# Attention stages of a vision tower: four stack buffers in place of two, and eight maxima rows in place of thirty-two

## The chip, the cores and the metric

The kernel runs as one launch on one NeuronCore of a Trainium2 chip. The metric is the device time in microseconds (us). The engines are TensorE (PE, with its weight loads as PEld), VectorE (DVE), ScalarE (ACT), GpSimd (POOL) and SyncE (SP, which here issues nearly all DMAs).

## The reference

Four layers over 4 sequences of 512 tokens (513 with a class token), width 256, 16 heads of 16. Three of the layers have softmax attention; the core of one is

```python
qkv = jnp.einsum('bysd,ed->byse', x, w_qkv) + b_qkv
logits = jnp.einsum('bhqd,bhkd->bhqk', q, k) / math.sqrt(HEAD_DIM)
attn = jax.nn.softmax(logits, axis=-1)
vals = jnp.einsum('bhqk,bhkd->bhqd', attn, v)
```

The second of them rotates queries and keys and adds an ALiBi term, `min(k - q, 0)` times a slope of the head, to the logits; the third shares key heads. Between them lie a linear attention, an attention within segments, and feed-forward layers with experts. Layer norm comes before each, the residual is added after.

## The kernel before

The program is a row of stages with a barrier of all engines between them. `stage_attn` runs three times: first with 512 keys (`k0` = 1, the class token isn't there yet), then with 513 keys and ALiBi ("the alibi stage"), then with 513 keys. For 513 the last key row is an odd one (`over`).

A stage works on 16 units (`NU`) of 4 heads. Queries and keys lie in HBM as stacks (`q_stacks`, `k_stacks`): each float32 value is split into three bf16 parts, and six pairings of the parts make 96 rows (`R0`). In SBUF a unit has a tile `QS` and a tile `KS` of 128 partitions. Rows 0 to 95 come by DMA. Of the other 32 rows, the last 8 carry the negated row maximum of each query in two bf16 parts (in `QS`) and a one-hot pattern per head (in `KS`), so that the second product comes out with the maximum subtracted; the 24 between are zero.

Each unit takes two passes. Pass 1 (L802, L796) multiplies 120 rows to get the logits in a PSUM `slot` of which there are two, and DVE reduces each to maxima (L934, in the alibi stage L930 with a bias `G1` that POOL makes at L1066). Then DVE brings the maxima together ("mm"), PE transposes them (L816, L813), and DVE and ACT copy the 32 rows into `QS` ("mt", L706 and L1028). Pass 2 (L859, in tile `S2`) multiplies all 128 rows, ACT takes the exponential (L1023), and PE multiplies with the values (L778, L774).

The units overlap. `steps` writes an order by hand: step u does pass 1 of unit u + 1, pass 2 of unit u, and the output of unit u - 1 (ACT copies it out at L1010, PE turns it at L823, DVE divides at L968 and frees the PSUM slots, PE turns it back at L834). `plan` lists the items of a step; all engines walk the same list. Steps 1 to 14 are seven turns of a loop (`Fori`) with two steps in its body; steps -1, 0, 15 and 16 stand alone.

There are two `QS` and two `KS` buffers. SP's `load` issues the stacks of a unit when the buffer's former unit has made its last pass-2 product, and the values when an earlier output has been copied out:

```python
if again:
    e.wait_ge(s2_ready, (2 * i + r - 1) * N2)
for dst, src in ((QS, QSD), (KS, KSD)):
    e.dma_start(dst[r][0:R0, :, :], ...).then_inc(loaded[r], 16)
```

PE waits for `loaded` ahead of the first product of pass 1 (L790, seen at L802). At the head of a stage DVE clears tiles, clears the 32 rows of both `QS` (L884) and copies the pattern `hot` into both `KS` (L885, which raises `own`); PE waits for `own`, and with an odd key row SP does too, before its first load. In the alibi stage SP first issues the tables `D1`, `D2`, `slopes`, `slopes_over` and `DL`, and POOL waits for all five.

`x_slots`, 10 MB in HBM, is zeroed by one DMA from a tile of zeros, issued before a norm stage (L2640, `clear_slots`); the linear stage that follows loads its `mask` on the same queue (L1114), and its DVE waits for the mask first of all (L1202).

Of the kernel before, what the change touches and what calls it, by code (L numbers as in the profile page):

```python
# [19 lines left out]
BF16 = mybir.dt.bfloat16  # L20
# [6 lines left out]
P = 128  # L27
# [52 lines left out]
def build(nc, a, out):  # L80
    ctx = ExitStack()
    with ctx:
# [23 lines left out]
        zero = sb("zero", [P, D])  # L106
# [454 lines left out]
        def stage_attn(k0, alibi):  # L561
# [47 lines left out]
            M = st.sb("M", [P, NQ, RA // GH, GH])  # L609
            m1 = st.sb("m1", [P, NQ, GH], BF16)  # L610
            ML = st.sb("ML", [P, RA // GH, GH])
# [21 lines left out]
            loaded = [st.sem(f"loaded{r}") for r in range(2)]  # L633
# [9 lines left out]
            hot_ready = st.sem("hot_ready")  # L643
            own = st.sem("own")
# [14 lines left out]
            def steps(e, step):  # L659

                step(-1, 1, -1, slots_before(-1, False), True, False, False)
                step(0, 0, 0, slots_before(0, False), True, True, False)
# [3 lines left out]
                step(NU - 1, 1, NU // 2 - 1, slots_before(NU - 1, False), False, True, True)  # L666
                step(NU, 0, NU // 2, slots_before(NU, False), False, False, True)

# [34 lines left out]
            def maxima_rows(copy, r, ps, i0, i1):  # L703

                q0, q1 = QP[i0][0], sum(QP[i1 - 1])
                return copy(QS[r][R0:R1, :, q0:q1], ps[0:RA, 0:q1 - q0].rearrange("p (o t) -> p o t", o=1)  # L706
                            .to_broadcast([RA, GH, q1 - q0]))

            with nc.Block() as block:
                @block.sync  # L710
                def _(e):
                    e.dma_start(hot[R0:R1, :, :], a["hot"]).then_inc(hot_ready, 16)
                    e.dma_start(over_rows[:, :], a["over_rows"]).then_inc(hot_ready, 16)
                    if alibi:
                        e.dma_start(D1[:, :], a["alibi_q"]).then_inc(tables_in, 16)
                        e.dma_start(D2[:, :], a["alibi_k"]).then_inc(tables_in, 16)
                        e.dma_start(slopes[:, :], a["slopes"]).then_inc(tables_in, 16)
                        e.dma_start(slopes_over[:, :], a["slopes_over"]).then_inc(tables_in, 16)
                        e.dma_start(DL[:, :], a["alibi_over"]).then_inc(tables_in, 16)
                    def load(i, r, again):  # L720
                        if again:
                            e.wait_ge(s2_ready, (2 * i + r - 1) * N2)
                        for dst, src in ((QS, QSD), (KS, KSD)):
                            e.dma_start(dst[r][0:R0, :, :], src.rearrange(
                                "m b s (d g j) t -> (m b) (s d) g j t", d=HD, j=GH)[i, :, r]).then_inc(loaded[r], 16)
                        if again:
                            e.wait_ge(ou_ready, 2 * i + r + 1)
# [9 lines left out]

                    if over:
# [2131 lines left out]
```

## Time and profile before

| | |
|---|---|
| time, median of 3 runs | 3645.64 us (3639.68 to 3648.52) |
| profiled execution | 3655.7 us |
| its span, first to last instruction | 3653.7 us |
| mean granted clock of TensorE | 0.823 |
| PE busy | 2571.3 us (70%) |
| DVE busy | 1893.5 us (52%) |
| ACT busy | 1025.2 us (28%) |
| POOL busy | 546.9 us (15%) |

Busy time is that of the whole span; stages have different limits. The granted clock is a share of 2.4 GHz, of which 0.5 stands for 1.2 GHz. In rows, `out<-in` names the tiles without their buffer number, and a bracket at the end is the time that the engine stood idle before it and what ended that.

### The profile page before, as it was taken

The numbers are of one execution on the slowest core, as the hardware profiler recorded it, in microseconds if no ns is written. First come the engines' busy times: TensorE is split into PE (matmuls) and PEld (weight loads), VectorE is DVE, ScalarE is ACT, GpSimd is POOL, SyncE is SP. The second block draws the span as 40 slices with busy tenths as digits, with TensorE's granted clock in tenths as the row PEclk, the third lists the DMA queues.
The fourth block names the chain that finished last, engine by engine and source line by source line (L and its number), as shares of the span: only waits on it lengthen the run. The fifth ranks groups of instructions, "written<-read, shape, count | busy, mean of one in ns | idle before, by whom it ended". The sixth has DMA issues, their size and how long they took to land. (4 is left out here: it accounts for less than half of the span.)

```text
span 3653.7 us, 50380 instructions
## 1 busy us (share of the span) xinstructions
PE 2571.3 (70%) x13164; PEld 1455.8 (40%) x13165; DVE 1893.5 (52%) x5124; ACT 1025.2 (28%) x1897; POOL 546.9 (15%) x494
## 2 busy tenths in 40 slices
PE   5577777767528477777799995636594547877787
PEld 3233334554325133333366664424362323333355
DVE  2566644532235577777555553894122436666543
ACT  2244542211111133333322211112131214444343
POOL 0000000140130343342200000333204000000111
PEclk9699987878759677767799997865797768898898
DMA  8411213022237311010000002001212551111000
GB/s 223 105 47 48 54 36 112 25 64 72 64 112 144 76 36 35 24 35 26 33 1 1 0 1 93 0 0 34 75 55 57 119 119 35 35 46 35 12 0 23
DMA packets 155524, 192.69 MB, mean 53 GB/s; under 512 B 19574, under 2 KB 138022, under 8 KB 154374
## 3 DMA queue, kind: packets, MB, share of 16 engines
q1 hardware_dynamic: 129606, 162.85, 17.1%
q0 software_dynamic: 13824, 16.93, 1.7%
q10 hardware_dynamic: 11968, 11.54, 0.9%
q8 instruction: 42, 0.69, 0.1%
q14 instruction: 84, 0.69, 0.1%
HBM read 108.21 MB, written 82.96 MB: 52 GB/s over the span
## 5 line engine op out<-in xcount | busy, mean ns | idle before, releaser
L1023 ACT ACTIVATE stage_E<-stage_S 128x513 f32<-128x513 f32 x800 | 470.4, 600 | 721.7 <-PE stage_S L859 370.3
L802 PE MATMUL stage_slot<-stage_KS,stage_QS 120*128 120x256 bf16 (+2 forms) x1280 | 427.9, 352 | 300.7 <-DMA stage_KS<-k_stacks 126.7
L934 DVE TENSOR_REDUCE stage_mx<-stage_slot 128x1 f32<-128x512 f32 (+2 forms) x768 | 362.5, 510 | 147.5 <-PE stage_slot L802 138.0
L802 PEld LDWEIGHTS stage_slot<-stage_KS,stage_QS 120*128 120x128 bf16 x1280 | 127.0, 103 | 632.4 <-DVE stage_mx L934 206.8
L859 PE MATMUL stage_S<-stage_QS,stage_KS 128*128 128x257 bf16 (+1 forms) x1536 | 329.1, 307 | 18.2 <-ACT stage_E L1023 14.0
L778 PE MATMUL stage_AV<-stage_E,stage_VG 128*32 128x257 f32 (+1 forms) x3072 | 290.4, 468 | 15.7 <-ACT stage_E L1023 13.4
L2185 PE MATMUL stage_gu<-stage_xT,FW 128*128 128x342 f32 x816 | 254.2, 455 | 0.0
L930 DVE CUSTOM_DVE_ANT_0 stage_scr<-stage_slot,stage_G 128x257 f32<-128x257 f32 (+1 forms) x512 | 205.5, 423 | 91.1 <-PE stage_slot L802 80.2
L859 PEld LDWEIGHTS stage_S<-stage_QS,stage_KS 128*128 128x128 bf16 x1536 | 136.6, 106 | 117.9 <-ACT stage_E L1023 52.3
L2185 PEld LDWEIGHTS stage_gu<-stage_xT,FW 128*128 128x128 f32 x816 | 155.1, 192 | 68.0 <-issue 2.6
L298 PE MATMUL stage_tr<-ident,stage_ln_xn 114*128 114x114 f32 x144 | 32.9, 406 | 208.7 <-DVE stage_ln_xn L223 208.7
L1066 POOL TENSOR_SCALAR stage_G<-stage_D,stage_SL 128x969 f32<-128x969 f32 x64 | 173.7, 2713 | 15.2 <-POOL stage_G L1066 9.4
L429 PE MATMUL stage_pv<-ATW,stage_xb 128*114 128x512 f32 (+1 forms) x240 | 127.7, 668 | 59.7 <-DVE stage_vs L499 59.7
L994 DVE SCALAR_TENSOR_TENSOR stage_S<-stage_D,stage_SL,stage_S 128x513 f32<-128x513 f32 (+3 forms) x256 | 140.0, 553 | 45.1 <-PE stage_S L859 41.8
L2202 PE MATMUL stage_py<-FW,stage_h 128*114 128x256 f32 x612 | 149.5, 380 | 10.7 <-DVE stage_ya L2353 10.7
L2012 PE MATMUL stage_bk<-FW,stage_hT 128*128 x416 | 113.3, 411 | 56.3 <-issue 39.2
L359 POOL TENSOR_TENSOR H<-H,stage_tmp 114x256 f32 x72 | 52.4, 727 | 611.4 <-DVE stage_tmp L348 607.2
L2365 DVE TENSOR_TENSOR stage_h<-stage_sg,stage_gu 128x342 f32<-128x342 f32 x102 | 52.1, 510 | 174.7 <-ACT stage_sg L2254 169.4
L2055 POOL DMA_INDIRECT stage_XN<-y_slots,stage_pos x72 | 82.9, 1152 | 390.9 <-DMA y_slots<-stage_ys 369.5
L1985 PE MATMUL stage_bk<-FW,stage_xT 128*128 x352 | 137.9, 542 | 4.6 <-issue 3.7
L2254 ACT ACTIVATE stage_sg<-stage_gu 128x342 f32<-128x342 f32 x102 | 46.6, 457 | 296.9 <-PE stage_gu L2185 296.8
L437 PE MATMUL stage_pq<-XT,ATW 128*128 x384 | 101.4, 415 | 40.2 <-ACTq L464 28.9
(293 smaller groups left out, 3991.8 us busy)
## 6 DMA issues: line engine op xcount, KB each, us to landing
q_stacks<-stage_part SPq DMA_DIRECT2D x72, 256.5 KB, 6.5
k_stacks<-stage_part SPq DMA_DIRECT2D x72, 256.5 KB, 7.7
stage_QS<-q_stacks SPq DMA_DIRECT2D x48, 384.8 KB, 4.3
stage_KS<-k_stacks SPq DMA_DIRECT2D x48, 384.8 KB, 5.2
stage_VG<-v_rows SPq DMA_DIRECT2D x48, 256.0 KB
stage_xs<-x_slots SPq DMA_DIRECT2D x44, 256.0 KB, 2.8
y_slots<-stage_ys ACTq DMA_DIRECT2D x44, 256.0 KB, 2.2
v_rows<-stage_vs SPq DMA_DIRECT2D x48, 228.0 KB
```

Source lines behind the costliest of these rows:

```text
L429: m = e.matmul(pv[n % 2][0:qn, :], xb[:, kb, q0:q0 + qn], ATW[:, kb, 512:1024], start=kb == 0, stop=kb == KB - 1)
L778: m = e.matmul(AV[VW * j:VW * j + VW, W0 + h0:W0 + h0 + hw], VG[r][0:cn, c, VW * j:VW * j + VW], E[(r * NC + c) % 2 * GH + j][0:cn, h0:h0 ...
L802: e.matmul(ps[0:qn, 0:hw], QS[r1][0:RP, j, q0:q0 + qn], KS[r1][0:RP, j, h0:h0 + hw], start=True, stop=True).then_inc(slot_ready, 1)
L859: m = e.matmul(tile[0:cn, W0 + h0:W0 + h0 + hw], KS[r][0:R1, j, c0:c0 + cn], QS[r][0:R1, j, h0:h0 + hw], start=True, stop=True)
L930: e.tensor_tensor_reduce(scr[n % 2][0:qn, 0:hw], ps[0:qn, 0:hw], G1[0:qn, j, C0 - q0 + h0:C0 - q0 + h0 + hw], 1.0, -BIG, ALU.add, ALU.max, ...
L934: e.tensor_reduce(mx[0:qn, i, j, h:h + 1], ps[0:qn, 0:hw], AX.X, ALU.max)\
L994: e.scalar_tensor_tensor(out=v, in0=D2[0:cn, C0:C0 + T - c0], scalar=SL[r][0:cn, j:j + 1], in1=v, op0=ALU.mult, op1=ALU.add).then_inc(sa_r ...
L1023: e.activation(E[(r * NC + c) % 2 * GH + j][0:cn, :], S2[(r * N2 + s) % 2][0:cn, W0:W0 + T], ACT.Exp, scale=HD ** -0.5).then_inc(e_ready, 1)
L1066: e.tensor_scalar(G1[:, j, :], D1[:, :], SL[r1][:, j:j + 1], None, ALU.mult)\
L1985: m = e.matmul(o, xT[r][:, kb, g, :], FW1[:, kb, bass.ds(col, GW)], start=kb == 0, stop=kb == KB - 1)
L2185: m = e.matmul(gu[slot][g][:, 0:CW], FW1[:, kb, w0:w0 + P], xT[r][:, kb, :], start=kb == 0, stop=kb == KB - 1)
L2202: m = e.matmul(y, hb[(r * NX + x) % 2][b][:, TP * j:TP * j + TP], FW2[:, x * NHB + b, :], start=b == 0, stop=b == NHB - 1)
```

## The change

In `stage_attn` there are four `QS` and `KS` buffers (`NW`), with a `loaded` semaphore each. The stacks of unit u are loaded when unit u - 4 has made its last pass-2 product, so up to three units ahead; the loop body has four steps, and the loop turns three times. The 24 zero rows are gone: pass 1 multiplies 96 rows, pass 2 multiplies 104, and maxima tiles and copies have 8 rows. No rows of `QS` are cleared; the pattern rows of the four `KS` are copied by ACT, and readers wait for `kh_ready` once. SP issues the first unit's stacks at the head before the tables, and waits for `own` only ahead of the values. `D1` and `D2` lie in `ATW`. The tile of zeros moves into the linear stage: POOL clears it, and SP issues the zeroing of `x_slots` behind the mask's load and waits for it there. The core of the diff:

```diff
             R0 = NSLOT * HD
-            R1 = P
-            RA = R1 - R0
-            RP = R1 - 2 * GH
-            PA = RA // GH - 2
+            RA = 2 * GH
+            R1 = R0 + RA
+            NW = 4
...
-            QS = [st.sb(f"QS{r}", [P, GH, T], BF16) for r in range(2)]
-            KS = [st.sb(f"KS{r}", [P, GH, T], BF16) for r in range(2)]
+            QS = [st.sb(f"QS{w}", [P, GH, T], BF16) for w in range(NW)]
+            KS = [st.sb(f"KS{w}", [P, GH, T], BF16) for w in range(NW)]
...
-                D1 = st.sb("D1", [P, 2 * T - (T - QCH[-1][0])])
-                D2 = st.sb("D2", [P, 2 * T - (T - QCH[-1][0])])
+                D1, D2 = (ATW[:, kb, 0:T + QCH[-1][0]] for kb in range(KB))
...
-                with e.Fori(0, (NU - 2) // 2) as i:
-                    step(2 * i + 1, 1, i, slots_before(2 * i + 1, True), True, True, True)
-                    step(2 * i + 2, 0, i + 1, slots_before(2 * i + 2, True), True, True, True)
...
+                with e.Fori(0, NU // NW - 1) as i:
+                    for m in range(1, NW + 1):
+                        middle(NW * i + m, m, i)
+                for m in range(1, NW - 1):
+                    middle(NU - NW + m, m, NU // NW - 1)
...
-                        if again:
-                            e.wait_ge(s2_ready, (2 * i + r - 1) * N2)
+                    def load_qk(u, i, r, w):
+                        if isinstance(u, int) and u < NW:
+                            pass
+                        else:
+                            e.wait_ge(s2_ready, (u - NW + 1) * N2)
...
+                    load_qk(0, 0, 0, 0)
+                    if alibi:
+                        e.dma_start(D1[:, :], a["alibi_q"]).then_inc(tables_in, 16)
...
+                    load_qk(1, 0, 1, 1)
                     if over:
                         e.wait_ge(own, 2)
-                    load(0, 0, False)
-                    load(0, 1, False)
-                    with e.Fori(1, NU // 2) as i:
-                        load(i, 0, True)
-                        load(i, 1, True)
+                    load_v(0, 0, 0)
+                    load_v(1, 0, 1)
+                    load_qk(2, 1, 0, 2)
+                    load_qk(3, 1, 1, 3)
+                    with e.Fori(0, NU // NW - 1) as i:
+                        for m in range(NW):
+                            load_v(NW * i + 2 + m, 2 * i + 1 + m // 2, m % 2)
+                            load_qk(NW * i + NW + m, 2 * i + 2 + m // 2, m % 2, m)
...
-                        e.memset(VL[r][:, :], 0.0)
-                        e.memset(QS[r][R0:R1, :, :], 0.0)
-                        e.tensor_copy(KS[r][R0:R1, :, :], hot[R0:R1, :, :].to_broadcast([RA, GH, T])).then_inc(own, 1)
+                        e.memset(VL[r][:, :], 0.0).then_inc(own, 1)
+                    e.wait_ge(hot_ready, 32)
...
+                    e.wait_ge(hot_ready, 32)
+                    for w in range(NW):
+                        e.activation(KS[w][R0:R1, :, :], hot[R0:R1, :, :].to_broadcast([RA, GH, T]), ACT.Copy).then_inc(kh_ready, 1)
...
                     e.dma_start(mask[:, :, :], a["kv_mask"]).then_inc(mask_in, 16)
+                    e.wait_ge(zero_made, 1)
+                    e.dma_start(XSD.rearrange("(n p) d -> p n d", p=P),
+                                zero[:, :].rearrange("p (o d) -> p o d", o=1).to_broadcast([P, MAX_TILES, D])).then_inc(slots_zero, 16)
+                    e.wait_ge(slots_zero, 16)
...
+                    e.memset(zero[:, :], 0.0).then_inc(zero_made, 1)
...
-        stage_load(prefetch_attn(1, "lin"), clear_slots)
+        stage_load(prefetch_attn(1, "lin"))
```

## Rows read from the trace of the kernel before

**Rows 1.** Busy time by stretch: steps 1 to 14 of the three attention stages.

```profile
core 0: us, PE busy (x) PEld busy (x) DVE busy (x) ACT busy (x) POOL busy (x), PEclk, DMA share, GB/s
186.09:498.67 312.58, 241.31 (x1906) 99.06 (x1907) 207.80 (x420) 150.90 (x253) 0.00 (x0) 0.96 0.18 47
1286.07:1770.72 484.65, 367.79 (x2298) 149.64 (x2297) 348.23 (x1358) 165.54 (x266) 177.59 (x96) 0.72 0.11 30
3040.07:3418.51 378.44, 300.12 (x2298) 131.09 (x2299) 241.31 (x658) 160.88 (x266) 0.00 (x0) 0.91 0.15 39
```

**Rows 2.** PE's waits in those stretches, in their order: total us, times, longest.

```profile
PE stage_slot L802 <- DMA stage_KS<-k_stacks: 27.1, 14, 2.4
...
PE stage_slot L802 <- DMA stage_KS<-k_stacks: 13.1, 8, 2.3
...
PE stage_slot L802 <- DMA stage_KS<-k_stacks: 23.5, 14, 2.1
```

**Rows 3.** Timeline of steps 2 and 3, first stage: start, length, what.

```profile
210.09 0.42 DVE L968 TENSOR_TENSOR stage_ON<-stage_slot,stage_rec 114x256 f32<-114x256 f32 x1
...
212.19 0.39 PE L802 MATMUL stage_slot<-stage_KS,stage_QS 120*128 120x512 bf16 x1 [1.77 <-DMA stage_KS<-k_stacks]
...
235.28 0.39 PE L802 MATMUL stage_slot<-stage_KS,stage_QS 120*128 120x512 bf16 x1 [2.03 <-DMA stage_KS<-k_stacks]
```

**Rows 4.** Timeline of a step of the alibi stage, PE's first pass-1 product.

```profile
1425.24 0.61 PE L802 MATMUL stage_slot<-stage_KS,stage_QS 120*128 120x257 bf16 x2 [0.38 <-DVE stage_ON L968]
```

**Rows 5.** Busy time by stretch: one step of the first, last and alibi stage.

```profile
231.22:252.88 21.66, 16.44 (x137) 6.95 (x137) 14.73 (x30) 10.78 (x18) 0.00 (x0) 1.00 0.20 48
3204.09:3228.97 24.88, 19.51 (x165) 8.81 (x164) 17.22 (x47) 11.49 (x19) 0.00 (x0) 1.00 0.13 35
1422.68:1456.60 33.92, 26.47 (x166) 10.45 (x165) 24.86 (x97) 11.82 (x20) 11.73 (x8) 0.70 0.08 21
```

**Rows 6.** Timeline of PE in that step of the last stage.

```profile
3207.23 0.40 PE L802 MATMUL stage_slot<-stage_KS,stage_QS 120*128 120x257 bf16 x2 [1.12 <-DMA stage_KS<-k_stacks]
```

**Rows 7.** Timeline of the heads of the first, alibi and last stage.

```profile
141.98 0.43 SPq L724 DMA_DIRECT2D stage_KS<-k_stacks  x1
...
150.31 0.61 PE L802 MATMUL stage_slot<-stage_KS,stage_QS 120*128 120x512 bf16 x1 [25.00 <-DVE stage_KS L885]
...
1218.48 0.38 POOL L1036 TENSOR_SCALAR stage_slopes<-stage_slopes 128x64 f32<-128x64 f32 x1 [47.34 <-DMA stage_DL<-in_alibi_over]
1218.95 3.08 POOL L1038 TENSOR_SCALAR stage_slopes_over<-stage_slopes_over 128x16 f32<-128x16 f32 x1
...
1220.77 1.16 DVE L885 CAST stage_KS<-stage_hot 32x2052 bf16<-32x2052 f32 x1
...
1229.48 0.43 DVE L930 CUSTOM_DVE_ANT_0 stage_scr<-stage_slot,stage_G 128x257 f32<-128x257 f32 x1 [7.56 <-PE stage_slot L802]
...
2980.94 0.41 SPq L713 DMA_DIRECT2D stage_over_rows<-in_over_rows  x1
...
2990.61 0.43 SPq L724 DMA_DIRECT2D stage_KS<-k_stacks  x1
...
2995.97 0.59 PE L802 MATMUL stage_slot<-stage_KS,stage_QS 120*128 120x257 bf16 x2 [31.24 <-DMA stage_KS<-k_stacks]
```

**Rows 8.** Timeline of the head of the linear stage.

```profile
564.22 3.75 PE L1135 MATMUL stage_pqk<-ATW,stage_xb 128*114 128x512 f32 x4 [3.46 <-POOL stage_xb L1120]
...
576.50 0.69 DVE L1202 TENSOR_TENSOR stage_qk<-stage_pqk,ROWS 114x512 f32<-114x512 f32 x1 [17.19 <-DMA stage_mask<-in_kv_mask]
```

**Rows 9.** DVE's loop in the alibi stage: min/median/max ns, first and last start.

```profile
L663 DVEq COMPARE_BRANCH  x5: 68/68/68, 1418.5 to 1699.8; - x5
L663 DVEq FUSED_REGOPS  x5: 85/85/85, 1421.3 to 1702.6; - x5
```

**Rows 10.** PE's loop of a feed-forward stage, and one turn of it by stretch.

```profile
L2134 PEldq FUSED_REGOPS  x2: 58/61/64, 1823.7 to 1961.9; - x2
...
L2134 PEldq COMPARE_BRANCH  x2: 76/142/208, 1961.6 to 2095.1; - x2
...
1961.60:2095.10 133.50, 127.57 (x514) 90.52 (x513) 71.72 (x213) 28.71 (x50) 3.61 (x2) 1.00 0.00 0
```

More of the change, by code:

```diff
@@ L631, in stage_attn @@
             C0 = QCH[-1][0]
-            loaded = [st.sem(f"loaded{r}") for r in range(2)]
+            loaded = [st.sem(f"loaded{w}") for w in range(NW)]
             v_loaded = [st.sem(f"v_loaded{r}") for r in range(2)]
@@ L701, in plan, with maxima_rows @@
                 return out
[L703 removed]
+            def maxima_rows(copy, w, ps, i0, i1):
                 q0, q1 = QP[i0][0], sum(QP[i1 - 1])
[L706 removed]
+                return copy(QS[w][R0:R1, :, q0:q1], ps[0:RA, 0:q1 - q0].rearrange("p (o t) -> p o t", o=1)
                             .to_broadcast([RA, GH, q1 - q0]))
@@ L711, in _, with load_v @@
                 def _(e):
-                    e.dma_start(hot[R0:R1, :, :], a["hot"]).then_inc(hot_ready, 16)
+                    e.dma_start(hot[R0:R1, :, :], a["hot"][P - R0 - RA:P - R0]).then_inc(hot_ready, 16)
                     e.dma_start(over_rows[:, :], a["over_rows"]).then_inc(hot_ready, 16)
[L714 to L720, printed above, removed]
-                        if again:
-                            e.wait_ge(s2_ready, (2 * i + r - 1) * N2)
-                        for dst, src in ((QS, QSD), (KS, KSD)):
[L724 to L727, printed above, removed]
+                    def load_qk(u, i, r, w):
[3 more added lines that the diff above has]
+                            e.wait_ge(s2_ready, (u - NW + 1) * N2)
+                        for dst, src in ((QS, QSD), (KS, KSD)):
+                            e.dma_start(dst[w][0:R0, :, :], src.rearrange(
+                                "m b s (d g j) t -> (m b) (s d) g j t", d=HD, j=GH)[i, :, r]).then_inc(loaded[w], 16)
+                    def load_v(u, i, r):
+                        if not (isinstance(u, int) and u < 2):
+                            e.wait_ge(ou_ready, u + 1)
                         v = VD.rearrange("m b t c -> (m b) t c")
@@ L752, in _, with step @@
                     e.wait_ge(own, 2)
-                    def step(u, r, pair, n0, do1, do2, do3):
+                    def step(u, r, pair, w, quad, n0, do1, do2, do3):
                         n = 0
                         r1 = 1 - r
-                        pair1 = pair + (1 if r else 0)
+                        w1 = (w + 1) % NW
+                        quad1 = quad + (1 if w == NW - 1 else 0)
                         def next_slot():
@@ L848, in step @@
                                     e.wait_ge(slot_used, 2 + n0)
+                                    if isinstance(u, int) and u == 0:
+                                        e.wait_ge(kh_ready, NW)
                                     e.wait_ge(v_loaded[r], VLD * (pair + 1))
@@ L888, in _, with step @@
                         e.sem_inc(g_used, 1)
-                    def step(u, r, pair, n0, do1, do2, do3):
+                    def step(u, r, pair, w, quad, n0, do1, do2, do3):
                         n = 0
@@ L1002, in _, with step @@
                     e.sem_inc(ou_ready, 2)
-                    def step(u, r, pair, n0, do1, do2, do3):
+                    e.wait_ge(hot_ready, 32)
+                    for w in range(NW):
+                        e.activation(KS[w][R0:R1, :, :], hot[R0:R1, :, :].to_broadcast([RA, GH, T]), ACT.Copy).then_inc(kh_ready, 1)
+                    def step(u, r, pair, w, quad, n0, do1, do2, do3):
                         for c in range(NC):
@@ L1027, in step @@
                             e.wait_ge(slot_ready, n0 + N1 + (4 if do3 else 0))
-                            maxima_rows(lambda out, x: e.activation(out, x, ACT.Copy), 1 - r, slot[1], *MT[1]).then_inc(slot_used, 1)
+                            maxima_rows(lambda out, x: e.activation(out, x, ACT.Copy), (w + 1) % NW, slot[1], *MT[1]).then_inc(slot_used, 1)
                     steps(e, step)
@@ L1040, in _, with step @@
                         e.wait_ge(pool_own, 2)
-                    def step(u, r, pair, n0, do1, do2, do3):
+                    def step(u, r, pair, w, quad, n0, do1, do2, do3):
                         if not (do1 and alibi):
@@ L2664, in _ @@
                 e.memset(eps[:, :], LN_EPS)
-                e.memset(zero[:, :], 0.0)
                 e.memset(MLOW[:, TP:2 * TP], 1.0).then_inc(tables_loaded, 1)
```

61 lines of the change are left out of this document (35 added, 26 removed).

## The prediction

> **What bounds the kernel now.** I read first the busy time of each engine in the three attention stages, over the fourteen steps that repeat in each [rows 1]: 312.58, 484.65 and 378.44 us, 1175.67 of a span of 3653.7. No engine is full in any of them: PE, the busiest, has 241 of 313, 368 of 485 and 300 of 378 us. So a step is bound by its handovers, and the next view is what PE waited for there [rows 2]: in all three the same row, the first product of a unit (L802) waiting for the query and key stacks, 14, 8 and 14 times, 27.1, 13.1 and 23.5 us. The timeline of one step [rows 3] shows that it is a true hole: PE stands 1.77 us before the product at 212.19, while DVE's normalisation that frees its PSUM slot has ended at 210.51. The load can't be early today: its buffer is that of the unit whose last products are made just before the step begins. Single steps with their granted clock come next [rows 5, 6], then the heads of the stages [rows 7], the linear stage [rows 8], and the branches of loops [rows 9, 10].
>
> **Loads three units ahead.** With four buffers the load of unit u + 3 is issued at the start of step u and is needed two steps, some 40 us and more, later; a pair landed 5.4 us after its second issue (2990.61 to 2995.97, [rows 7]). So the wait goes. What is late next is DVE: the product needs a PSUM slot that DVE's normalisation (L968) frees at 210.51, so PE would start at about 210.66 and not 212.19; 0.25 of each wait stays in the stages without alibi. In an alibi step whose load was in time PE still waited 0.38 for that same L968 [rows 4], with PE's handover 0.47. Gain: 27.1 - 14 x 0.25 = 23.6; 13.1 - 8 x 0.47 = 9.3; 23.5 - 14 x 0.25 = 20.0; together **52.9 us**. The alibi stage is the doubtful one, as DVE is busiest there (348 of 485 us); a step of it that was in time took 33.92 us [rows 5], fourteen such are 474.9, which is 9.8 below the 484.65, so I count its waits too. Bounds: nothing there (43.6 in all), or the whole raw 63.7.
>
> **The clock.** In the first stage a step granted 1.00 took 21.66 us with a wait of 2.03 [rows 3, 5]. Without late load and at full clock a step is then 21.66 - 1.78 = 19.88, fourteen of them 278.3; from 312.58 that leaves 34.3, of which 23.6 are the waits and **10.7** the stretches at 1.2 GHz. A mean clock of 0.96 there is 25 us at that level, so one such microsecond costs 0.43. In the last stage the step at full clock took 24.88 with a wait of 1.12, so 24.01 [rows 5, 6]; fourteen are 336.1, so 378.44 - 20.0 - 336.1 = 22.3 us are clock. The waits are the longest idle time that PE has in a step of the first stage, and I take all 10.7 there; in the last, PE also has shorter waits for DVE at each handover, and I take half, **11**. In the alibi stage (clock 0.72) the step that was in time was granted 0.70, no more than the mean, so I take nothing. Bounds: 0 and 33, and in the alibi stage a drift of 0.03 of clock either way, which over 484.65 us is 29 us at 1.2 GHz, 12 us.
>
> **The heads.** Before, DVE zeroes and fills the rows (the cast, L885, ends this work) and PE waits for it; in the two stages with the odd key row SP waits too. That work goes to ACT as four copies of 8 x 2052. The nearest row is ACT's copy of 32 x 1028, 1.02 us; four of twice the length are some 8 us, ended about 11 us after the stage's start, while the first reader comes after a whole first pass, some 16 us after the first product: hidden; without that cover at most 8 us a stage. First stage: pair issued at 141.98, landed at about 147.3, PE began at 150.31: **3.0**. Last stage: issue moves from 2990.61 to right behind the issue at 2980.94, so 2981.9, landing 2987.2 in place of 2995.97: **8.8**. Alibi stage: products would be ready ten us earlier, but DVE's first pass needs POOL's first G1, and POOL waits for the tables, which now queue behind the first pair. That pair is 770 KB, about 3 us by the 5.4 us in which a pair lands; POOL would start at 1221.5 and not 1218.48. Against it POOL's 128 x 16 operation took 3.08 us while the 128 x 64 one before took 0.38; it ended at 1222.03, just behind DVE's cast (1220.77 + 1.16) [rows 7]. That DVE work leaves, so I price it at 0.3. First G1 then ends where it ended before, about 1226, and DVE begins at 1226 and not 1229.48: **3.5**; if the 3.08 is its own time, 0.7.
> The Trainium skill (SBUF — State Buffer, Who interferes with whom) says that DVE and GpSimd share a port pair as an exclusive lock, and the second one blocks until the first has finished; by that rule the 2.8 us do go, and were the 3.08 a fixed cost the sum would be 2.8 less.
>
> **The zeroing of x_slots** moves from before the norm to behind the mask's load in the linear stage. Before, the mask queued behind 10 MB and DVE waited 17.19 us for it, until 576.50, while PE's first products were done at 564.22 + 3.75 [rows 8]. Now it lands first. POOL's memset of 128 x 256 stands ahead of its first copy, at most 0.5 us. DVE starts at about 568.5 but must then keep pace with PE's next product: **7**. Bounds 5 and 8.5. The 10 MB then run in a stage that issues no other transfer.
>
> **Fewer rows, and SP's queue.** Products contract 96 and 104 rows and not 120 and 128, and the maxima copies have 8 partitions and not 32; no row of before has these sizes. One product of 512 columns took 0.39 us [rows 3] and two of 257 together 0.40 [rows 6], so time goes by columns, and these stay, as do the 1024 columns of the maxima copies: 0. As bounds I take 0.05 us x 48 steps either way. SP's queue: each load of values now stands ahead of the next stacks' load, and both are released at the same step start; 0.
>
> **Sum:** 52.9 + 10.7 + 11 + 15.3 + 7 = 97 us. The profiled execution took 3655.7 us (span 3653.7 and 2 around it), so 3559 on its scale; it stands 10 us above the median of 3645.6, and on that scale the forecast is **3549**.
>
> **Rivals.**
> *The longer loop body doesn't stay resident.* Bodies grow from two steps to four. DVE in the alibi stage already pays: from its taken branch to the next instruction 2.8 us, each time [rows 9], with a body of 2 x 97 instructions that work [rows 5], and hidden, as it has nothing to do there. PE pays nothing for a body of 514 matmuls and as many weight loads: 0.3 us [rows 10]. After it has about 4 x 137 to 4 x 166 of each. If that no longer fits, PE stands 2.8 us at two taken branches in each of three stages: 17, and with the clock term of a step (10.7 / 14) behind each 22; the time is 3566 to 3571. For it: the size passes what any row shows to fit. Against: by a quarter only.
> The Trainium skill (Runtime: NRT & Kernel Launch, Instruction fetch mechanics) gives the window as two pages of 256 instructions, beyond which a taken branch stalls; for PE the trace disagrees (over 1,000 instructions, 0.3 us, [rows 10]); by the rule the sum would be 17 less.
> *The clock gives nothing back*: falls follow the other handovers instead. 97 - 22 = 75, so 3571. For it: the alibi stage stays at 0.72 with mostly short waits.
> *The wait is only replaced*: the shift in the alibi stage and half of the last is swallowed by DVE's chain; 30 less and no clock: 3600. Against: DVE stood idle in the same hole.
> *The change doesn't do what it says*: stacks still late, as SP stands at the values' load. Only heads and mask remain, 22: 3624. Against: both waits end at the same step start.
> *Slower:* the clock falls in the two plain stages to the alibi stage's level, as PE then waits for DVE at every product instead of once a step. From 0.96 and 0.91 to 0.72 is 150 and 144 us more at 1.2 GHz, at 0.43 126 us. It decides from about 0.81 on, where it has eaten the 75 of the other terms; at 0.72 the time is 3697. Against: the plain stages already have those waits, at 0.96 and 0.91.
>
> **Chances.** Forecast 0.60; loop bodies 0.13; no clock 0.13; replaced 0.05; not done 0.03; slower clock 0.04; a cost I see no row for 0.02. The range reaches up to the third case with a little over, 3592, and down by the upper bounds of the clock (11), of the alibi stage's drift (12) and of the waits (11) to 3515. A measurement tells about 0.3% (11 us) from no change: faster 0.94, same 0.02, slower 0.04.
>
> **What would show it.** Right: no row of L802 waiting for k_stacks in the loops; that product waits about 0.25 for L968; steps of 20, 33 and 25 us; clocks of 1.00 and 0.95 in the plain stages; first products about 6.5 us after the heads' start; L1202 waiting for PE, not for the mask; DVE's first operation of the alibi stage waiting for POOL. Wrong: holes of 2 to 3 us in PE behind each taken branch; a clock no higher than before; a stack load still landing in the step that uses it.

## The result, and the profile after

The changed kernel took 3583.7 us (median of 4 runs, 3579.57 to 3592.91) against 3644.8 us for the kernel before in the same runs: ratio 0.9837, 95% interval 0.9814 to 0.9859, so 61 us faster. The forecast was 97 us faster. The time lies inside the range, and the direction is right, but more than a third of the gain isn't there. The profiled execution took 3579.57 us; in the experiments further down the kernel before took 3630 to 3633 us, so kernels of different runs are compared by their ratios.

The same fourteen steps of each stage, busy time by stretch, beside [rows 1], with the same columns (the clock is the third number from the end), as in all rows of this kind below:

```profile
183.88:465.79 281.91, 234.41 (x1906) 96.01 (x1907) 206.81 (x420) 150.73 (x253) 0.00 (x0) 0.98 0.16 47
1240.29:1725.90 485.61, 390.70 (x2298) 152.00 (x2297) 348.35 (x1358) 165.26 (x267) 176.95 (x96) 0.65 0.10 28
2983.55:3346.20 362.65, 307.28 (x2298) 133.29 (x2299) 241.94 (x658) 160.75 (x266) 0.00 (x0) 0.88 0.13 37
```

The first stage came out almost as forecast (281.9, forecast 278.3). The alibi stage won nothing (485.6 after 484.7) and the last half of its share (362.7, forecast 347.4). In both, the granted clock went down: from 0.72 to 0.65 and from 0.91 to 0.88. PE made the same number of products and was busy 23 us longer in the alibi stage and 7 us longer in the last. One execution is no exact measure of a stretch: a run further down that leaves the code of these stages as it is had 278.9, 491.2 and 360.8 us, whose sum is within 1 us of this one.

What PE waited for in those stretches, first, alibi and last (total us, times, longest), beside [rows 2]:

```profile
PE stage_slot L814 <- DVE stage_ON L983: 2.2, 14, 0.2
...
PE stage_slot L814 <- DVE stage_mx L942: 51.9, 94, 0.9
...
PE stage_slot L814 <- DVE XT L996: 9.2, 14, 0.7
...
PE stage_slot L814 <- DVE stage_ON L983: 2.1, 13, 0.2
```

L814 is the pass-1 product (L802 before), L983 the normalisation (L968 before). No row of these loops waits for a stack any more. The wait behind it is 0.16 us a step in the first stage (forecast 0.25) and 0.39 in the alibi stage (5.4 us in all, forecast 0.47). So the loads did what they should, and the time went elsewhere.

Two steps of the last stage, and one wait of the second, show where. A fall, here and below, is a change of the granted clock from 1.00 to 0.50, and a low stretch is the time until it rises again.

```profile
3012.43:3036.55 24.12, 19.68 (x166) 8.93 (x165) 17.23 (x47) 11.48 (x19) 0.00 (x0) 1.00 0.16 45
3113.01:3141.97 28.96, 25.72 (x166) 10.65 (x165) 17.33 (x47) 11.47 (x20) 0.00 (x0) 0.71 0.13 36
```

```profile
3122.79 0.28 PE L814 MATMUL stage_slot<-stage_KS,stage_QS 96*128 96x256 bf16 x1 [0.67 <-DVE XT L996]
```

A step at full clock took 24.1 us, as forecast (24.01); four of the fourteen took 29 to 30, because the clock fell to 1.2 GHz soon after this wait and stayed there for 17 us. Before, the low stretches of this stage were more (18) and short (at most 6.8 us); after, they are 8, of up to 17 us, and their sum is larger (88.8 us after 71.6). In the alibi stage the low level took 341 us in place of 270.

The heads, first, alibi and last, beside [rows 7]:

```profile
141.67 0.42 SPq L720 DMA_DIRECT2D stage_KS<-k_stacks  x1
...
147.09 1.01 PE L814 MATMUL stage_slot<-stage_KS,stage_QS 96*128 96x512 bf16 x2 [22.37 <-DMA stage_KS<-k_stacks]
...
1167.59 0.30 SPq L711 DMA_DIRECT2D stage_hot<-in_hot  x1
...
1177.83 0.26 POOL L1056 TENSOR_SCALAR stage_slopes_over<-stage_slopes_over 128x16 f32<-128x16 f32 x1
...
1181.98 0.43 DVE L942 CUSTOM_DVE_ANT_0 stage_scr<-stage_slot,stage_G 128x257 f32<-128x257 f32 x1 [13.51 <-POOL stage_G L1084]
...
2932.89 7.31 ACT L1020 ACTIVATE stage_KS<-stage_hot 8x2052 bf16<-8x2052 f32 x4 [22.19 <-DMA stage_over_rows<-in_over_rows]
...
2937.51 0.59 PE L814 MATMUL stage_slot<-stage_KS,stage_QS 96*128 96x257 bf16 x2 [22.26 <-DMA stage_KS<-k_stacks]
```

And the head of the linear stage, beside [rows 8]:

```profile
528.95 0.33 SPq L1134 DMA_DIRECT2D stage_mask<-in_kv_mask  x1
...
534.59 0.69 DVE L1227 TENSOR_TENSOR stage_qk<-stage_pqk,ROWS 114x512 f32<-114x512 f32 x1 [8.74 <-PE stage_pqk L1160]
```

DVE's first operation now waits for PE, not for the mask. Put together from the timelines of both kernels:

| stretch | before | after | forecast | measured |
|---|---|---|---|---|
| first stage's head to its first product | 9.66 | 6.66 | -3.0 | -3.0 |
| its steps 1 to 14 | 312.58 | 281.91 | -34.3 | -30.7 |
| linear stage: mask issued to next residual | 133.19 | 126.72 | -7 | -6.5 |
| alibi head to DVE's first product | 17.32 | 14.39 | -3.5 | -2.9 |
| its steps 1 to 14 | 484.65 | 485.61 | -9.3 | +1.0 |
| last head to its first product | 15.44 | 6.63 | -8.8 | -8.8 |
| its steps 1 to 14 | 378.44 | 362.65 | -31.0 | -15.8 |

The measured column sums to -67; the first and last units of the three stages, outside the fourteen steps, took some 5 us more (why isn't shown), which leaves the 61. The two profiled executions differ by more, 76 us: the other 14 lie in stages that the change leaves alone, and the one before stood 11 us above its median, the one after 4 below. So of the 36 us that are missing, 29 lie in the steps, and 25 of these in the two stages whose clock went down.

PE's loop pays nothing at its end. The row gives min/median/max ns of the branch of PE's sequencer over the three stages, where the shortest are those of the last turns, which don't jump back:

```profile
L664 PEldq COMPARE_BRANCH  x9: 76/211/222, 262.3 to 3294.9; - x9
```

### The profile page after: what moved, and what is told of

Its sections match the earlier page's. It is cut to its first block and busy times, and to the rows that moved or that the text cites. A ratio compares the mean times of both kernels' runs of the same rounds, so it can differ in the third digit from the quotient of the medians.

```text
span 3577.8 us, 49441 instructions
## 1 busy us (share of the span) xinstructions
PE 2592.5 (72%) x13164; PEld 1451.5 (41%) x13165; DVE 1874.4 (52%) x5111; ACT 1045.9 (29%) x1909; POOL 543.4 (15%) x495
## 5 line engine op out<-in xcount | busy, mean ns | idle before, releaser
L814 PE MATMUL stage_slot<-stage_KS,stage_QS 96*128 96x256 bf16 (+2 forms) x1280 | 441.3, 360 | 221.3 <-DVE stage_mx L942 68.7
L814 PEld LDWEIGHTS stage_slot<-stage_KS,stage_QS 96*128 96x128 bf16 x1280 | 128.3, 104 | 569.4 <-DVE stage_mx L942 218.9
L873 PE MATMUL stage_S<-stage_QS,stage_KS 104*128 104x257 bf16 (+1 forms) x1536 | 341.8, 317 | 17.7 <-ACT stage_E L1041 13.6
L790 PE MATMUL stage_AV<-stage_E,stage_VG 128*32 128x257 f32 (+1 forms) x3072 | 298.7, 480 | 14.6 <-ACT stage_E L1041 13.4
L873 PEld LDWEIGHTS stage_S<-stage_QS,stage_KS 104*128 104x128 bf16 x1536 | 141.9, 108 | 126.2 <-ACT stage_E L1041 57.5
L1084 POOL TENSOR_SCALAR stage_G<-ATW,stage_SL 128x969 f32<-128x969 f32 x64 | 173.5, 2711 | 13.3 <-POOL stage_G L1084 9.3
L1009 DVE SCALAR_TENSOR_TENSOR stage_S<-ATW,stage_SL,stage_S 128x513 f32<-128x513 f32 (+3 forms) x256 | 140.0, 553 | 42.1 <-PE stage_S L873 38.8
L2227 PEld LDWEIGHTS stage_py<-FW,stage_h 128*114 128x114 f32 x612 | 107.3, 177 | 51.5 <-DVE stage_ya L2378 12.2
```

What stands on the lines that cost most here:

```text
L790: m = e.matmul(AV[VW * j:VW * j + VW, W0 + h0:W0 + h0 + hw], VG[r][0:cn, c, VW * j:VW * j + VW], E[(r * NC + c) % 2 * GH + j][0:cn, h0:h0 ...
L814: e.matmul(ps[0:qn, 0:hw], QS[w1][0:R0, j, q0:q0 + qn], KS[w1][0:R0, j, h0:h0 + hw], start=True, stop=True).then_inc(slot_ready, 1)
L873: m = e.matmul(tile[0:cn, W0 + h0:W0 + h0 + hw], KS[w][0:R1, j, c0:c0 + cn], QS[w][0:R1, j, h0:h0 + hw], start=True, stop=True)
L1009: e.scalar_tensor_tensor(out=v, in0=D2[0:cn, C0:C0 + T - c0], scalar=SL[r][0:cn, j:j + 1], in1=v, op0=ALU.mult, op1=ALU.add).then_inc(sa_r ...
L1084: e.tensor_scalar(G1[:, j, :], D1[:, :], SL[r1][:, j:j + 1], None, ALU.mult)\
L2227: m = e.matmul(y, hb[(r * NX + x) % 2][b][:, TP * j:TP * j + TP], FW2[:, x * NHB + b, :], start=b == 0, stop=b == NHB - 1)
```

## Experiments

**The loads undone.** First theory: the loads brought the time, and the clock took some of it back once the waits were gone.

```diff
-                            e.wait_ge(s2_ready, (u - NW + 1) * N2)
+                            e.wait_ge(s2_ready, (u - 1) * N2)
```

(and each stack load issued ahead of the values of the same unit, as before)

> One part undone: the changed kernel with its four buffers, but the stacks of a unit issued as late as in the kernel before (when the unit two earlier has made its last pass-2 product). Theory (the time came from the loads, and in the alibi stage and partly in the last the clock took it back): the fourteen steps of the first stage go from 281.9 back to about 312 us, those of the last from 362.7 to about 378, and the alibi stage stays within 5 us of 485.6 while its granted clock rises from 0.65 to about 0.72 because PE stands still more; 3584 + 46, about 3630 us. Rival (the time came from the fewer rows and from the pattern rows that ACT copies): first stage under 290, at most 3600 us. Rival for the alibi stage alone (DVE sets its step, so PE's wait is hidden whatever the clock): 485 us again, but with the clock at 0.65.

Measured: 3672.5 us, ratio 1.0117 (1.0070 to 1.0164), slower than the kernel before. Its steps:

```profile
180.28:508.99 328.71, 260.82 (x1906) 101.18 (x1906) 209.89 (x420) 150.72 (x252) 0.00 (x0) 0.88 0.17 45
1278.01:1779.46 501.45, 404.58 (x2298) 159.24 (x2298) 349.12 (x1358) 165.27 (x266) 178.58 (x96) 0.62 0.11 30
3032.22:3438.75 406.53, 344.02 (x2298) 142.42 (x2299) 242.32 (x658) 160.70 (x266) 0.00 (x0) 0.74 0.14 37
```

None of the three theories had this. The waits for the stacks were back at 26.9, 13.0 and 17.2 us, no longer than in [rows 2], yet the steps took 16, 17 and 28 us more than before, at 0.88, 0.62 and 0.74 in place of 0.96, 0.72 and 0.91. So something else in the change lowers the clock, and the loads are worth more than the whole result.

**One wait shortened.** In the run of the changed kernel seven falls of eight in the last stage stood within 3 us behind the wait for L996.

```diff
+                    if s == GH + 4 and do3 and not alibi:
+                        out.append(("o2",))
...
-                    if s == (GH if alibi else GH + 3) and do3:
+                    if s == GH and do3 and alibi:
```

> One wait taken from the changed kernel in the two stages without alibi: the turning back of an output (L846, L852) stands just ahead of a pass-2 product instead of just ahead of a pass-1 product, so that PE has a product to make while DVE copies the outputs out (the wait for L996, 7.9 us in the first stage and 9.2 us in the last). Theory (in the last stage the clock now falls behind this wait, 7 falls of 8, and that gave back what the loads had brought): the falls go with the wait, clock from 0.88 to 0.97 or more, the last stage's steps from 362.7 to about 330 us, the first stage's from 281.9 to about 272; 3584 - 42, about 3542 us. Rival (the clock goes by the work done, not by the waits): clock still 0.88, only the waits themselves go, 362.7 to about 354 and 281.9 to about 274; about 3567 us. Second rival: DVE or the exponentials on ACT are late next and nothing is won, 3584 us.

Measured: 3577.2 us, ratio 0.9856 (0.9802 to 0.9909), no different from the changed kernel's 0.9837.

```profile
2981.46:3348.15 366.69, 311.57 (x2298) 134.01 (x2299) 242.09 (x658) 160.93 (x266) 0.00 (x0) 0.86 0.13 37
```

The time is that of the second rival. But the edit halved the wait, from 9.2 us to 4.6, and did not take it away, and it left a second wait behind it. The total, and the two waits of one step:

```profile
PE stage_slot L816 <- DVE XT L998: 4.6, 14, 0.4
...
3020.66 0.41 PE L816 MATMUL stage_slot<-stage_KS,stage_QS 96*128 96x257 bf16 x2 [0.34 <-DVE XT L998]
3021.47 0.28 PE L816 MATMUL stage_slot<-stage_KS,stage_QS 96*128 96x257 bf16 x1 [0.40 <-DVE stage_mx L948]
```

There are nine falls now, with low stretches of 3.4 to 17 us, and eight of them stand within 3 us behind the first wait of this pair. So the falls did not leave that place of the step, and whether the wait is their cause is not shown by this run.

**Idle products in the alibi stage's waits.**

```diff
+                            if what == "p1" and not av_open:
+                                for f in range(4):
+                                    e.matmul(AV[:, 0:W0], QS[w][0:R0, f, 0:P], KS[w][0:R0, f, 0:W0], start=True, stop=True)
```

> In the alibi stage alone, PE makes four idle products of 255 columns (into columns of the values' PSUM tile that nothing reads) ahead of each pass-1 product that comes before the step's first product with the values; there PE waits 0.81, 0.72, 0.6 and 0.4 us for DVE and POOL's bias. The results are the same. Theory (the stage gained nothing because the clock falls there each step and stays down for 24 us): with PE at work in those waits the clock stays up longer, from 0.65 to 0.80 or more, and the steps go from 485.6 to between 445 and 470 us, although PE has more to do. Rival (DVE's chain sets the step): the clock rises, the time stays within 5 us of 485.6. Rival (the clock goes down with the work that PE does): clock 0.65 or lower, and the steps get longer by what the idle products add, up to 490 to 510 us.

Measured: 3564.7 us, ratio 0.9821 (0.9777 to 0.9865). The alibi steps, and PE's branch in that loop:

```profile
1238.27:1723.11 484.84, 401.39 (x2802) 194.47 (x2801) 348.79 (x1358) 165.50 (x266) 178.54 (x96) 0.77 0.10 29
```

```profile
L664 PEldq COMPARE_BRANCH  x3: 83/3458/3717, 1371.1 to 1651.1; - x3
```

The clock rose from 0.65 to 0.77, but the steps stayed at 484.8, as the first rival said. Two of the fourteen took 37.5 us, the others some 34.2: with the idle products PE's loop had 1,905 instructions (counted from branch to branch, registers and semaphores included; 1,617 without) and its two taken branches cost 3.5 and 3.7 us, which is 7 us of it.

**Pass 1 begun earlier.**

```diff
-            P0, P1 = 3 if alibi else 4, N2 - 2
+            P0, P1 = 1, N2 - 2
```

> The changed kernel with pass 1 of the next unit begun at pass-2 product 1 of a step, not 3 (alibi) or 4: its products are spread over a longer part of the step, which the early loads make possible. Theory (the alibi step is a run of handovers between PE and DVE that are too dense while pass 1 runs, and the clock follows them): PE's waits for L942 fall from 51.9 us, the alibi steps go from 485.6 to about 465 us, the plain stages change by under 10 us; about 3565 us. Rival (DVE is busy in the first part of a step with the biases of pass 2, and pass 1 begun there only moves the waits ahead): PE's waits stay near 52 us and the alibi steps within 5 us of 485.6. Second rival: the early part of the step, where PE has no products with the values to make, gets a longer row of short waits, the clock falls further, and the steps get longer by 5 to 20 us.

Measured: 3581.8 us, ratio 0.9862 (0.9814 to 0.9910). The second rival holds for the alibi stage (502.15 us, clock 0.61), while the first stage took 277.62 at 1.00 and the last 373.04 at 0.80. Not a way out.

**The rows.** What the run with late loads shares with the changed kernel, and not with the kernel before, is above all the number of rows that a product multiplies. Two runs test that, one from each side: the changed kernel with 32 maxima rows, and the kernel before with eight.

```diff
-            RA = 2 * GH
-            R1 = R0 + RA
+            R1 = P
+            RA = R1 - R0
+            RP = R1 - 2 * GH
+            PA = RA // GH - 2
```

(pass 1 multiplies `RP` rows, the 32 rows of the four `QS` are cleared at the head, and PE waits for `kh_ready` ahead of pass 1)

> One part undone: the changed kernel with its four buffers and early loads, but with 32 maxima rows as before (24 of them zero; pass 1 multiplies 120 rows and not 96, pass 2 128 and not 104). Theory (the granted clock falls with the rows that a product multiplies: late loads on the changed kernel gave 0.88, 0.62 and 0.74 where the kernel before, with the same loads and more rows, had 0.96, 0.72 and 0.91; this ate the forecast gain): clock from 0.98, 0.65 and 0.88 up to 1.00, about 0.75 and 0.95 or more; the fourteen steps go from 281.9 to about 279, from 485.6 to about 465 and from 362.7 to about 345 us; with some 5 us lost at three heads about 3550 us. Rival (the rows cost nothing and give nothing, as their number does not change a product's 0.39 us, and the clock falls by the four-step loops or by the order of the loads): clock and steps as in the changed kernel, about 3590 us. Second rival (32 rows more work for the copies of the maxima): steps up to 5 us a stage longer.

Measured: 3521.7 us, ratio 0.9712 (0.9683 to 0.9740).

```profile
179.63:457.40 277.77, 230.21 (x1906) 96.33 (x1907) 206.35 (x420) 150.97 (x253) 0.00 (x0) 1.00 0.16 48
1227.93:1693.26 465.33, 353.12 (x2298) 143.97 (x2297) 347.03 (x1358) 165.55 (x266) 177.33 (x96) 0.76 0.10 29
2945.69:3289.41 343.72, 284.20 (x2298) 127.18 (x2299) 241.58 (x658) 160.94 (x267) 0.00 (x0) 0.97 0.14 39
```

```diff
-            R1 = P
-            RA = R1 - R0
-            RP = R1 - 2 * GH
-            PA = RA // GH - 2
+            RA = 2 * GH
+            R1 = R0 + RA
+            RP = R0
+            PA = 0
```

> One part alone: the kernel before, with its two buffers, two-step loops and late loads, but with eight maxima rows (pass 1 multiplies 96 rows, pass 2 104). Theory (the clock falls with the rows): clock from 0.96, 0.72 and 0.91 to about 0.88, 0.62 and 0.74, the steps from 312.6 to about 327, from 484.7 to about 500 and from 378.4 to about 405 us; about 3695 us, slower than before. Rival (rows give nothing): 3632 within 10 us, clocks as before. Second rival (fewer rows only make heads and copies shorter): 5 to 15 us faster than before.

Measured: 3697.6 us, ratio 1.0195 (1.0165 to 1.0224).

```profile
181.72:514.12 332.40, 266.31 (x1906) 102.49 (x1907) 210.36 (x420) 150.98 (x253) 0.00 (x0) 0.86 0.17 44
1296.07:1797.83 501.76, 404.58 (x2298) 158.64 (x2298) 349.48 (x1358) 165.53 (x267) 178.60 (x96) 0.61 0.11 30
3060.99:3463.96 402.97, 338.80 (x2298) 141.10 (x2299) 242.42 (x658) 160.88 (x267) 0.00 (x0) 0.76 0.13 36
```

The steps of both came out as the theory had them, within 6 us each; the whole time of the first is 28 us lower than expected, half of it because the kernel before, too, was 15 us faster in these runs. The kernel before with eight rows (two-step loops) and the changed kernel with late loads (four-step loops) agree in the sum of the steps, 1237.1 and 1236.7 us: the loops' length is not in it. Steps and clock of the four combinations, each from one profiled execution:

| | first | alibi | last | ratio |
|---|---|---|---|---|
| late loads, 32 rows (before) | 312.6 at 0.96 | 484.7 at 0.72 | 378.4 at 0.91 | 1 |
| late loads, 8 rows | 332.4 at 0.86 | 501.8 at 0.61 | 403.0 at 0.76 | 1.0195 |
| early loads, 8 rows (changed) | 281.9 at 0.98 | 485.6 at 0.65 | 362.7 at 0.88 | 0.9837 |
| early loads, 32 rows | 277.8 at 1.00 | 465.3 at 0.76 | 343.7 at 0.97 | 0.9712 |

With either loads, dropping the 24 zero rows lowers the clock of every stage and costs 61 us of the steps (late) or 43 us (early). With either number of rows, the early loads bring 89 us (32) or 107 us (8). The rest is untouched: a product of 512 columns and 96 rows takes 0.39 us, as in [rows 3] with 120 rows, DVE's copy of the maxima 1.22 us with 8 partitions and 1.22 with 32, ACT's 1.01 and 1.02. In the first stage PE's waits are the same list in both kernels with early loads (10.9, 10.5, 7.9, 5.2 and 4.3 us), and still one has three falls of the clock and the other none. In the last stage both have falls behind the same wait of 0.67 us: with 32 rows six, each with a low stretch of 3.4 us; with eight rows seven, four of them with one of 17. What a row costs shows in the granted clock alone.

**Rows in pass 2 alone.**

```diff
-            RA = 2 * GH
-            R1 = R0 + RA
+            R1 = P
+            RA = R1 - R0
+            RP = R0
+            PA = 0
```

> The changed kernel with 128 rows in pass 2 alone (the 24 zero rows stand behind the eight maxima rows, so that pass 1 multiplies 96 rows as in the changed kernel); the copies of the maxima have 32 rows. The two passes stream about as many columns. Theory (each product's rows count for the clock, whichever pass makes it): about half of the 62 us between the changed kernel and the one with 32 rows comes back, 3553 us within 12, the clock of the last stage about 0.93 and that of the alibi stage about 0.71. Rival (only the rows of pass 1 count, whose products stand between short waits): 3580 us or more. Rival (only pass 2's, or it is the copies of 32 rows that count): 3530 us or less.

Measured: 3548.3 us, ratio 0.9772 (0.9746 to 0.9799), half way as expected, but not half way in each stage:

```profile
179.42:457.21 277.79, 230.23 (x1905) 96.29 (x1906) 206.40 (x420) 150.90 (x252) 0.00 (x0) 1.00 0.17 48
1234.56:1715.73 481.17, 381.01 (x2298) 150.89 (x2297) 348.79 (x1358) 165.54 (x266) 177.47 (x96) 0.68 0.10 28
2966.26:3310.11 343.85, 284.12 (x2298) 127.06 (x2299) 241.69 (x658) 160.94 (x267) 0.00 (x0) 0.97 0.14 39
```

In the two plain stages the rows of pass 2 bring back all of it, in the alibi stage 4 us of 20; there the rows of pass 1 are worth the other 16. The same alibi code took 485.6, 491.4 and 491.2 us in three executions with eight rows and 465.3 and 467.4 in two with 32, so only pass 1's part, 14 to 16 us, stands clear of the scatter. In the plain stages this run can't tell pass 2's rows from the 32-row transposes and copies of the maxima, which came back with them.

**A faster version.** With 32 rows and the output moved as above:

```diff
+            R1 = P
...
+                    if s == GH + 4 and do3 and not alibi:
+                        out.append(("o2",))
```

> Two changes to the changed kernel: 32 maxima rows again, and in the stages without alibi the turning back of an output ahead of a pass-2 product. With eight rows the second edit took the wait for L996 away in the last stage and brought nothing, as the clock fell at other places and stayed down for 10 to 17 us. Theory (with 32 rows the six falls that the last stage has left, each behind that wait, go with it): clock 1.00 in the first and last stage, the last stage's steps from 343.7 to about 330, the first's from 277.8 to about 274; 3522 - 17, about 3505 us. Rival (the falls move as they did with eight rows, and DVE is late next): last stage 340 or more, about 3518 us or more.

Measured: 3520.2 us, ratio 0.9699 (0.9673 to 0.9726), which can't be told from 0.9712. The last stage's clock rose to 0.99 with two falls left, and its steps took 341.8 us: the falls went, and the rival was right about the time.

Then idle products again, now with 128 rows and fewer of them:

```diff
+                            if what == "p1" and not av_open:
+                                for f in range(2):
+                                    e.matmul(AV[:, 0:W0], QS[w][0:R1, f, 0:P], KS[w][0:R1, f, 0:W0], start=True, stop=True)
```

> As the run with 32 rows and the moved output, and in the alibi stage PE makes two idle products of 255 columns and 128 rows, which nothing reads, ahead of each pass-1 product that comes before the first product with the values. Four of them with 96 rows had brought the clock there from 0.65 to 0.77 and no time, as DVE sets much of the step and PE's four-step loop paid 3.2 us at two taken branches. Theory (two of them fit in the loop's instructions, and at the higher clock the alibi steps near the 30.5 us that the fastest two took): alibi clock above 0.85, steps from 465 to 440 to 455 us. Rival (DVE's chain and the idle products' own time take it back): 460 to 470 us at a higher clock. Second rival: the two taken branches cost 3.2 us each even so.

Measured: 3501.6 us, ratio 0.9640 (0.9613 to 0.9668).

```profile
1233.85:1678.37 444.52, 332.30 (x2550) 152.14 (x2549) 345.90 (x1358) 165.56 (x266) 177.32 (x96) 0.91 0.11 31
```

```profile
L666 PEldq COMPARE_BRANCH  x3: 83/3372/3787, 1356.0 to 1615.1; - x3
```

The clock theory and the second rival hold together: 0.91 and 444.5 us, with the two branches paid. Two versions with a shorter loop, one idle product at each place, and two at five of the nine places:

```diff
-                                for f in range(2):
+                                for f in range(1):
```

> As the run with 32 rows, the moved output and two idle products ahead of the alibi stage's early pass-1 products, but with one idle product in place of two: PE's loop of four steps then has 1,689 instructions and not 1,761, which paid 3.4 and 3.8 us at its two taken branches; 1,617 paid 0.3. Theory (the loop's size sets that price, and one idle product holds much of the clock): branches 0.3 us, clock 0.80 to 0.90, alibi steps 435 to 452 us, about 3498 us. Rival (one is not enough for the clock): clock under 0.80, 455 to 467 us, about 3515 us. Second rival: the branches cost 3 us at 1,689 too.

```diff
-                            if what == "p1" and not av_open:
+                            if what == "p1" and not av_open and x[0] % 2 == 0:
```

> As that run, with two idle products ahead of five of the nine early pass-1 products of a step (every second pair): 1,697 instructions. Theory (the places with the longest waits, 0.81 and 0.72 us, matter): branches 0.3 us, clock 0.85 or more, alibi steps 430 to 445 us, about 3492 us. Rival: clock and time as with one product everywhere. Second rival: the branches cost 3 us here too.

Measured: 3501.3 us, ratio 0.9634 (0.9605 to 0.9664), and 3516.8 us, 0.9682 (0.9653 to 0.9710). Alibi steps 438.0 and 438.3 us, both at 0.91, with branches at 0.2 us, so the theory holds there, and one idle product did as much as two. But the last stage's loop, whose 1,617 instructions are the same as ever, paid at one of its two taken branches in the first of the two and at both in the second. PE's branch in the second, alibi stage and last stage, and the last stage's steps:

```profile
L666 PEldq COMPARE_BRANCH  x3: 76/207/208, 1356.7 to 1604.0; - x3
...
L666 PEldq COMPARE_BRANCH  x3: 83/3432/4853, 3020.6 to 3231.7; - x3
```

```profile
2925.49:3281.73 356.24, 284.54 (x2298) 128.90 (x2299) 240.87 (x658) 160.91 (x267) 0.00 (x0) 0.97 0.14 38
```

What was won in one loop was paid in the next. The fastest, at 0.9634, takes some 130 us off the kernel before.

**The zeroing undone.**

```diff
-        stage_load(prefetch_attn(1, "lin"))
+        stage_load(prefetch_attn(1, "lin"), clear_slots)
```

(and its lines in the linear stage gone)

> One part undone: the changed kernel with the zeroing of the slots before the norm, as before the change. Theory (the mask waits behind it, 17 us before): from the mask's issue to the next residual in the linear stage 133 us as in the kernel before, not 126.7; the rest as in the changed kernel, so 3590 us, which this measurement can hardly tell from 3584. Rival (the transfer of 10 MB lengthens the linear stage where it now runs): that stretch shorter than 126.7 apart from the mask.

Measured: 3582.4 us, ratio 0.9876 (0.9844 to 0.9909), whose interval overlaps the changed kernel's. DVE's first operation of the linear stage waits for the mask again:

```profile
534.73 0.69 DVE L1221 TENSOR_TENSOR stage_qk<-stage_pqk,ROWS 114x512 f32<-114x512 f32 x1 [17.57 <-DMA stage_mask<-in_kv_mask]
```

The theory holds: from the mask's issue to the next residual 136.1 us, 9.4 more than with the zeroing moved. The 10 MB that now run beside the stage do not show as a cost.

## Why the prediction was right and wrong

- **The wait for the stacks.** Right. It is gone, what is late next at that product is the normalisation, and the steps at full clock took what was forecast: 19.85 us (19.88) in the first stage, 24.1 (24.01) in the last.
- **The clock, where rows stay.** The mechanism was right. With early loads and 32 rows the steps are 34.8, 19.3 and 34.7 us shorter than before; the forecast had 34.3, 9.3 and 31.0. The last was sized a little low, and the alibi stage too low, as its clock rose as well, from 0.72 to 0.76.
- **Fewer rows.** This is the step that failed. It read the price of a row from the duration of a product, found that "time goes by columns", and put 0, with a bound of 2.4 us. The durations are as it said. The price was 43 us in the steps (281.91 + 485.61 + 362.65 against 277.77 + 465.33 + 343.72), 45 us by the ratios, by way of the granted clock, which that step left out. That the time lies in the range all the same is luck in part: the room below the gain was put there for another rival (no clock back), and no term of the sum had room for 43 us.
- **The clock terms of the changed kernel** (10.7 and 11) then came in part or not at all: in the first stage three falls are left, some 1.5 us each (steps of 21.4 us beside 19.85), in the last the low stretches got longer.
- **The heads.** Right, each within 0.6 us. The alibi tables came 9.76 us after the head's start and not 6.32, 3.4 later (forecast 3); POOL's 128 x 16 operation took 0.26 us and not 3.08, with DVE's cast gone (forecast 0.3). The Trainium skill (SBUF — State Buffer, Who interferes with whom) has the second of DVE and GpSimd block on their shared port pair until the first has finished, and the trace agrees: 2.8 us less, with the same operation on the same tile. The run of the kernel before with eight rows bears it out: there POOL's 128 x 64 operation stood beside DVE's clearing and cast and took 3.34 us (0.38 in the kernel before), and the 128 x 16 one behind it 0.26. That the later of the two is the one that blocks is not shown: by the start times POOL's was the earlier, by 0.13 and 0.26 us. ACT's four copies took 7.31 us (estimate 8), hidden.
- **The zeroing.** Right in kind: DVE waits for PE and starts 5.6 us after the mask's issue, where it was 14.1. At the next residual 6.5 us of that are left by the profiled executions of before and after, 9.4 by the run that undoes it (forecast 7).
- **The rivals.** The clock that gives nothing back came near in time (3571). That the falls which are left stand behind another handover (L996) fits it; but with the rows kept the loads do give the clock back (0.96 to 1.00 and 0.91 to 0.97), so the rows are what it missed. The clock that falls had the right direction in the alibi stage and the last, also for another reason. The loop that does not stay resident did not happen on PE in the changed kernel (0.21 us) but did in four of the experiments. It did happen on DVE in the last stage, where a turn now has 386 instructions and not 194: from its branch to its next instruction 3.1 and 2.9 us, before 0.3. Nearly all of it is hidden: the two steps that hold it took 24.6 and 24.5 us beside 24.1 to 24.3 at full clock.

## What to carry to other kernels

The duration of a product says nothing about what its rows are worth: before taking rows out of a stage bound by PE, read the granted clock of that stage, and try the edit alone, as a neat saving (24 zero rows) cost 1 to 2% here while the other half of the same change gained 3%. When a change joins two edits, undo each; here the one hid nearly half of the other. That a clock falls behind a certain wait says nothing of the cause until the wait has been taken away whole; here it was only halved.

## What the runs showed of the hardware

- Rows that are zero raise the granted clock: 0.61 to 0.72 (alibi), 0.76 to 0.91 (last) and 0.86 to 0.96 (first) with late loads, 0.65 to 0.76, 0.88 to 0.97 and 0.98 to 1.00 with early ones (the last of these hardly beyond the scatter, as another execution of the eight-row code had 0.99). Why is open, and so is what the transposes and copies of the maxima have in it in the plain stages. Rows added to pass 1 alone were not tried.
- Idle products raise it too: 0.65 to 0.77 with 96 rows, 0.76 to 0.91 with 128, and with one of 128 rows in each place as much as with two.
- A taken branch of PE cost 3.4 to 4.9 us in some loops and 0.21 in others, and size alone doesn't decide: turns of 1,689 and 1,697 instructions paid nothing, 1,761 and 1,905 paid, and the last stage's loop of 1,617 paid in two programs and not in the others, of which two have more code ahead of it. What decides is open. The Trainium skill (Runtime: NRT & Kernel Launch, Instruction fetch mechanics) gives PE room for 2,048 instructions, refilled 256 at a time; by that room every loop here would fit, and yet these branches took 3.4 to 4.9 us.
